# Five PSUM banks instead of three for the scores of the first two attention steps

**Trace summary.** The page is one execution under the profiler, slowest core; times in us unless marked ns, Lnnn a source line. Parts: engine busy times, 40 slices in busy tenths (PEclk is TensorE's granted clock), DMA queues, the critical chain, the costliest instruction groups (busy, mean ns, idle before and its releaser), DMA issues.

```text
span 852.4 us, 22266 instructions
## 1 busy us (share of the span) xinstructions
PE 814.2 (96%) x7570; PEld 550.2 (65%) x7570; DVE 724.2 (85%) x1814; ACT 555.8 (65%) x1158; POOL 477.4 (56%) x591
## 2 busy tenths in 40 slices
PE   3879999999999999999999999999999999999997
PEld 2334545454544555555544567899989999999996
DVE  7878999999999999999999648877687777777788
ACT  2157988888888888888978654455455454555432
POOL 6113334436667666776757773415555655645677
PEclk9569999999999999999999999999999999999999
DMA  7655455646565555556462111435555555554198
GB/s 203 148 132 124 115 132 119 139 120 143 132 153 144 136 139 130 147 122 159 115 158 60 42 41 57 148 100 153 167 163 168 172 150 178 164 170 151 58 321 274
DMA packets 107806, 120.31 MB, mean 141 GB/s; under 512 B 12944, under 2 KB 82640, under 8 KB 107696
## 3 DMA queue, kind: packets, MB, share of 16 engines
q1 hardware_dynamic: 97984, 99.87, 44.2%
q0 software_dynamic: 8640, 18.24, 6.2%
q10 hardware_dynamic: 1072, 0.79, 0.3%
HBM read 68.94 MB, written 49.11 MB: 138 GB/s over the span
## 4 chain that ended last, share of the span: by engine, by line
PE 78%; DVE 12%; POOL 4%; issue 4%; ACT 1%; DMA 1%; DVEq 0%; SPq 0%; POOLq 0%
PE ps_o L882 14%; PE ps_s L848 14%; PE ps_s L1017 10%; PE ps_turn L1034 6%; PE ps_o L1034 6%; PE ps_st L1034 5%; DVE neg_max L1332 5%; PE ps_st L1017 3%; PE ps_st L871 3%; PE ps_shared L835 3%; PE ps_turn L822 2%; PE ps_turn L826 2%; PE ps_shared L994 2%; PE ps_turn L894 2%; PE ps_shared L917 1%
## 5 line engine op out<-in xcount | busy, mean ns | idle before, releaser
L1332 DVE TENSOR_REDUCE neg_max<-ps_s 128x2 f32<-128x512 f32 x512 | 336.3, 677 | 23.3 <-PE ps_s L848 19.6
L1112 ACT ACTIVATE prob_place<-ps_st 128x512 f32<-128x512 f32 x512 | 293.2, 601 | 53.6 <-PE ps_st L871 49.4
L784 POOL DMA_INDIRECT pair_rows<-y_place,mark_row x142 | 136.5, 961 | 128.4 <-DVE mark_row L1568 70.7
L848 PE MATMUL ps_s<-k_place,place 48*128 48x256 bf16 x1024 | 183.0, 283 | 18.6 <-DVE neg_max L1332 10.3
L871 PE MATMUL ps_st<-place,k_place 51*128 51x256 bf16 x1024 | 180.2, 276 | 0.2
L704 POOL DMA_INDIRECT slot_rows<-row_place,choice_row x128 | 126.3, 987 | 45.9 <-issue 35.1
L1184 ACT ACTIVATE k_place<-prob_place 128x512 f32<-128x512 f32 (+1 forms) x144 | 82.7, 602 | 98.7 <-DVE prob_place L1544 97.4
L848 PEld LDWEIGHTS ps_s<-k_place,place 48*128 48x128 bf16 x1024 | 66.3, 95 | 122.3 <-issue 55.8
L882 PE MATMUL ps_o<-prob_place,v_aug 128*32 128x256 f32 x2048 | 145.2, 391 | 0.0
L1544 DVE TENSOR_SCALAR prob_place<-ps_s 128x512 f32<-128x512 f32 (+1 forms) x162 | 104.2, 654 | 9.2 <-ACT k_place L1184 2.3
L1017 PE MATMUL ps_s<-xT_parts,fc_parts 128*128 128x512 f32 (+1 forms) x351 | 83.7, 382 | 0.0
(11 more groups left out here) (187 smaller groups left out, 1409.9 us busy)
## 6 DMA issues: line engine op xcount, KB each, us to landing
k_parts<-qk_place SPq DMA_DIRECT2D x93, 128.0 KB
place<-q_parts SPq DMA_DIRECT2D x62, 192.0 KB, 3.6
k_place<-k_parts SPq DMA_DIRECT2D x62, 192.0 KB, 4.2
place<-in_w_fc SPq DMA_DIRECT2D x39, 256.0 KB, 3.0
place<-in_w_proj SPq DMA_DIRECT2D x39, 256.0 KB, 3.0
place<-slot_rows SPq DMA_DIRECT2D x32, 272.0 KB, 2.9
q_parts<-qk_place SPq DMA_DIRECT2D x32, 192.0 KB
q_parts<-qk_place SPq DMA_DIRECT2D x32, 128.0 KB
```

The source lines that it names most:

```text
L784: pool.indirect_dma_start(out=pair_rows, out_offset=bass.IndirectOffsetOnAxis(mark_row[:, j % V, q:q + 1], 0), in_=y[:, j % V, q, :], in_o ...
L848: done = pe.matmul(ps_s[S_BANK[h]][:, q, :], q_stack[part, b % U, h // 2, q * P:(q + 1) * P], k_stack[part, b % U, h // 2, :], start=True, ...
L1112: act.activation(probs[:, other(h) % 8, :, :], ps_st[h % 2][:, :, :], ACT.Exp, scale=SCALE).then_inc(exp_done, 1)
L1332: dve.tensor_reduce(neg_max[:, b % 2, :, h], ps_s[S_BANK[h]][:, :, :], AX.X, ALU.max, negate=True).then_inc(max_done, 1)
```

**Starting point.**

| | before |
|---|---|
| median of 3 runs | 854.59 us |
| profiled execution | 854.48 us, span 852.4 us |
| TensorE (PE) busy | 814.2 us, 96% |
| VectorE (DVE) busy | 724.2 us, 85% |
| ScalarE (ACT) busy | 555.8 us, 65% |
| GpSimd (POOL) busy | 477.4 us, 56% |
| mean granted TensorE clock | 0.975 |
| row maxima on VectorE | 512 of 677 ns, 336.3 us |
| scores on TensorE | 1024 matmuls, 183.0 us |

**Computes.**

```python
x = x + attention(layernorm(x))     # x: 32 x 256 x 128, 16 heads of depth 8
# scores = einsum('bhqd,bhkd->bhqk', q, k) / sqrt(8); softmax over k; times v; times wo; plus bo
x = x + moe(layernorm(x))           # 8 experts, the best 2 of each token, d_ff 512, and a shared expert
```

**Modification.** For the steps 0 and 1, down to head 9 of step 1 (the first 26 heads), the bank is the running number of the head modulo 5, over the three `ps_s` banks and the two `ps_st` banks. The heads after that go back to the old scheme of three. The wait of each score is worked out from the last earlier head in the same bank. The first transposed score waits until the first 26 maxima are taken. All other work, and its order on each engine, stays.

```diff
-    S_AGO = [next(n for n in range(1, H) if S_BANK[h - n] == S_BANK[h]) for h in range(H)]
+
+    ALONE = 10
+
+    def score_bank(b, h):
+        return (H * b + h) % 5 if H * b + h < H + ALONE else S_BANK[h]
+
+    def maxima_before(b, h):
+        n = H * b + h
+        return next((m + 1 for m in range(n - 1, max(-1, n - H), -1) if score_bank(m // H, m % H) == score_bank(b, h)), 0)
...
-        ps_s = [s_bank[n][:, :].rearrange("p (q t) -> p q t", q=QB) for n in range(3)]
+        ps_s = [a[:, :].rearrange("p (q t) -> p q t", q=QB) for a in s_bank + st_bank]
...
-                wait(pe, max_done, H * b + h + 1 - S_AGO[h])
+                wait(pe, max_done, maxima_before(b, h))
...
-                done = pe.matmul(ps_s[S_BANK[h]][:, q, :], q_stack[part, b % U, h // 2, q * P:(q + 1) * P],
+                done = pe.matmul(ps_s[score_bank(b, h)][:, q, :], q_stack[part, b % U, h // 2, q * P:(q + 1) * P],
...
                     if b == 0:
                         pe.wait_ge(rows_filled[0], 1)
+                        pe.wait_ge(max_done, H + ALONE)
...
-                dve.tensor_reduce(neg_max[:, b % 2, :, h], ps_s[S_BANK[h]][:, :, :], AX.X, ALU.max,
+                dve.tensor_reduce(neg_max[:, b % 2, :, h], ps_s[score_bank(b, h)][:, :, :], AX.X, ALU.max,
```

**Outcome.** Change in run time: -0.17%.

| | before | with the change |
|---|---|---|
| median (21 runs each) | 854.89 us | 853.36 us |
| lowest to highest | 852.18 to 856.13 us | 850.91 to 854.12 us |
| profiled execution, span | 854.48 us, 852.4 us | 852.55 us, 850.5 us |
| recorded mean granted clock of it | 0.975 | 0.997 |

The ratio is 0.9983, 95% interval 0.9975 to 0.999: 1.45 us faster (0.0017 x 854.89), within 0.9 to 2.1 us. The gain is small but clear of the measurement.

A forecast was written before the change was run, and what follows sets the result against it. VectorE was taken to bound the first two steps; 0.6 us from the second and 0 to 0.2 from the first made about 0.7, about 0.5 kept after half clock: 854.6 - 0.5 = 854.1 us, range 852.5 to 855.7 (8 in 10).

The forecast's parts named there:

- VectorE bounds these steps, and what can be won is its own idle time: First two steps, about 20 to 48 us: VectorE busy 12.01 and 11.90 of 14 us, idle 1.99 and 2.10 us.
- The 1.18 us that TensorE waits at 34.39 us is idle time of an engine that does not set the pace there: Second-step score: TensorE's 1.18 us wait for maxima, which two more banks remove, was taken as not setting the pace.
- The second step wins 0.6 us, 0.90 at most: Second step: maxima's turn moves up 0.54 us plus 0.36 us won before it; 0.6 us after semaphores and copies.
- The first step wins nothing to 0.2 us: First step: scores after the fourth wait for their stack from DRAM and projections, unmoved by banks; 0 to 0.2 us gained.
- Half of the gain is lost again at half clock if the clock comes back at the same instant: Step three, starting about 0.7 us earlier at half clock with TensorE full: 0.35 to 0.7 us kept, about 0.5.
- an earlier rise: TensorE's granted clock rises earlier because its work is bunched: about 852.5 us; no chance of its own given.
- The way to slower: Bunched TensorE work: clock rises later or falls again as at 64 us; 4 us more at half clock cost 2, 856.6 us.

The follow-up runs named there:

- the repeat: The change, unchanged, run again on another chip against the kernel before: 853.32 us against 854.78 us, ratio 0.9976.
- the partial edits: Four kernels with the change in part or with one wait put back, timed on one chip against the kernel before: 852.98 to 854.51 us against 854.91 us.

**Why the prediction was right, and which of its steps were off.**

It forecast 854.1 us, within 0.2%, with 0.5 us gained; 853.36 us was measured, in its range of 852.5 to 855.7 us, 1.45 us below the kernel before. The direction and the place of the gain were right, the size was not: nearly three times the 0.5 us was won. The range was 3.2 us wide, mostly for the clock's sake, so that the time fell inside says little of the sum behind the 0.5 us. That the gain stayed within 0.2% is in part luck: it was 0.17%, with an interval of 0.10 to 0.25%, and 0.24% in the repeat.

The main cause of the gain is one wait. In the scheme of three banks the numbering wraps between the steps: head 15 of step 0 and head 1 of step 1 share a bank, with one head between them. So TensorE held head 1, and behind it in its order the turn of the next input, v, the turn of the maxima, the two projections and head 9, for which VectorE then stood idle. With five banks head 1 goes out early. From VectorE's subtraction behind the maximum of head 9 in step 0 to the same subtraction in step 1 (interval 1, between the marks of the two steps) it takes 12.63 us in both traces of the change, and 13.80 and 13.81 us in the two of the kernel before. With only the heads 0 and 1 of step 1 moved to the idle banks it takes 13.03 us and the kernel 852.98 us against 854.91 us; with the whole change but head 1 held back until the maxima of step 0 are all taken, 13.61 us and 854.51 us against 854.91 us. So the one wait is worth 0.98 us of the 1.17 us in interval 1. The other 0.2 us stands ahead of the first cast of the maxima, and comes only where the heads 10 to 15 of step 0 have five banks too. This is shown for interval 1. The times of the whole kernel fit it but do not prove it by themselves: the recorded ratio is 0.9989 (0.998 to 0.9997) with head 1 held back, 0.9987 (0.9979 to 0.9996) with five banks in step 1 alone and 0.9989 in step 0 alone, and 0.9979 (0.997 to 0.9989) with the two heads alone, against 0.9983 and 0.9976 for the change.

The Trainium skill says the same of the order ("TensorE: Matmul & The Clock Gate", the part "Step-by-step: what each phase is for": matmuls stay in program order, only weight loads are pulled ahead), and the trace agrees: in the kernel before the turn starts at 34.93 us, 0.54 us after the held score (34.39 us), and with head 1 held back in the change at 34.44 us, again 0.54 us after it.

Point by point:

- "VectorE bounds these steps, and what can be won is its own idle time": right for the most part. Its idle fell by 0.33 us from 20 to 34 us and by 0.60 us from 34 to 48 us, but these stretches end at fixed times and do not hold the same work. In interval 1, which does, the idle fell from 2.10 to 1.38 us, 0.72 of the 1.17 us; the other 0.45 us is in VectorE's recorded busy time, 11.70 against 11.25 us. Maxima that follow one another without a wait overlap in the record and come 0.60 us apart (three in 1.89 us, in the row below), while one that had to wait takes its full 0.69 us. So a wait costs about 0.1 us more than the idle time listed for it; this is an estimate from these two spacings.

```profile
36.59 1.89 DVE L1341 TENSOR_REDUCE neg_max<-ps_s 128x2 f32<-128x512 f32 x3
```

- "The 1.18 us that TensorE waits at 34.39 us is idle time of an engine that does not set the pace there": this step failed. That row was the very wait that mattered. (Its 1.18 us are of the weight load; the matmuls stood idle for 0.71 us.) TensorE's idle was harmless to the maxima of that moment, but the fixed order carried the delay to the turn of the maxima and to head 9. VectorE's wait of 0.99 us before head 9 stayed as long as it was; the whole chain in front of it came earlier.
- "The second step wins 0.6 us, 0.90 at most": mis-sized, 1.17 us were measured. The cap added the 0.36 us that the row before head 2 lists and the 0.54 us between the end of the last part of the maxima and their turn. The traces give three terms: from the mark of step 0 to the first cast of the maxima 0.19 us (5.49 to 5.30), which the cap left out; from that cast to the last part 0.57 us (2.63 to 2.06), of which the wait before head 2 is 0.45 us, more than the 0.36 us listed, and a late head 1 another 0.1 us; and from there to the turn 0.38 us (0.72 to 0.34) of the 0.54 us. That is 1.14 us, and 0.03 more behind them.
- "The first step wins nothing to 0.2 us": 0.23 us in the one trace, at the edge of it, but it stands open as a mean. With three banks in step 0 its mark came at 29.34 to 29.36 us in four traces, with five banks at 29.06, 29.13, 29.55 and 29.98 us, as the stack of the fifth score landed. With five banks in step 0 alone the median was 0.89 us lower, and one trace can't say why.
- "Half of the gain is lost again at half clock if the clock comes back at the same instant": it did not come back at one fixed instant. From the mark of step 1 to that of step 3 the two traces of the change take 30.34 and 31.61 us, those of the kernel before 30.98 and 31.19 us. In both traces of the change the clock came back ahead of step 2's turn of the maxima, in the six others behind it; the prediction had named an earlier rise as a way to about 852.5 us. In the repeat a longer second fall took the time back.
- The way to slower, a clock that stays down for longer at its second fall, was seen (that 31.61 us), but in one of two executions of the same kernel, and it did not turn the sign.

The medians of these runs of 11 and 12 executions do not follow the order that interval 1 shows: two heads alone have the lowest, and five banks in step 0 alone came out 0.89 us below the kernel before. Most runs have some executions near 852 us among those near 855. Grouped afterwards, and so only as a check, by the recorded clock of each execution: those below 0.999 have medians of 853.54 us for the change (9 of 12 executions) against 854.85 us for the kernel before (20 of 23); and against 854.91 us (33 of 35) 853.89 us for step 1 alone (10 of 11), 853.92 us for the two heads (5 of 11), 854.61 us for the one wait put back (9 of 12) and 854.66 us for step 0 alone (6 of 11). The gains are 1.31, 1.02, 0.99, 0.30 and 0.25 us, against 1.17, 0.95, 0.77, 0.19 and -0.02 us in interval 1: the same order. The grouping was chosen after the times were seen, so it supports the account and does not show it. The kernel before against itself gives 0.22 us this way (854.63 against 854.85), which is the error to allow, so the 0.25 us of step 0 alone is no finding. Five of its 11 executions stood at 0.999 or more, which is what drew its plain median down.

**What to carry to other kernels.**

Where buffers are taken by the head's number within a step, look at the wrap: the uses of a buffer can be as close as two heads there (head 15 and head 1 here, and head 13 and head 15 before them), and one such wait holds everything that stands behind it in TensorE's order. Before calling an engine's wait harmless, follow what stands behind it in its order to the next thing that the bounding engine waits for. Two buffers at the wrap gave two thirds of the gain in interval 1 that five banks for 26 heads gave. And where a gain is near 1 us, an interval between two marks of the trace tells kernels apart where medians of a dozen runs do not: it repeated within 0.01 us (13.80 and 13.81 us, 12.63 and 12.63 us), and it separates five banks in step 1 alone (12.85 us) from the change with head 1 held back (13.61 us), whose recorded ratios are 0.9987 and 0.9989.

**What the runs showed of the hardware.**

The recorded clock and the durations disagree. In the stretch from 20 to 48 us the kernel before has a recorded clock of 0.50 and with the change 1.00, yet the same two matmuls of a projection take the same time, here in step 1 of the kernel before and then of the change:

```profile
39.08 1.22 PE L822 MATMUL ps_turn<-qk_place,wq_sb 128*128 128x256 f32 x2
```

```profile
37.67 1.22 PE L830 MATMUL ps_turn<-qk_place,wq_sb 128*128 128x256 f32 x2
```

At 2.4 GHz they take 0.70 us (at 69.45 us in the change). So TensorE ran at 1.2 GHz in both, and only the record differs; the repeat of the kernel before also recorded 1.00 there, with the same 1.22 us. The clock of a stretch is best read off a repeated matmul's duration. The Trainium skill warns of it ("TensorE: Matmul & The Clock Gate", the part "Seeing it yourself": the clock gate's trace events on trn2 have been seen to be unreliable), and these traces agree. A recorded mean of 0.975 against 0.997 is therefore no sign of more time at 1.2 GHz: among the 35 executions of the kernel before that were timed beside the partial edits, 11 had a recorded mean below 0.98, at 854.23 to 855.34 us, in the midst of the others. Means of 0.999 or more do go with lower times, 850.83 to 851.46 us for the change (3 of 12) and 852.36 to 853.91 us for the kernel before (3 of 23); none of those was profiled in full, so what differs in them stays open.

The fifth score of step 0 began at 22.60 to 22.62 us in all four traces with three banks in that step, and the mark of the step stood at 29.34 to 29.36 us. This is the row in the kernel before:

```profile
22.61 0.13 PEld L848 LDWEIGHTS ps_s<-k_place,place 48*128 48x128 bf16 x2 [0.53 <-DMA k_place<-k_parts]
```

The row names a DMA, but four starts within 0.02 us fit the wait for its bank better, since the second maximum ends just before (an inference from their agreement). With five banks the fifth score began at 22.32, 22.40, 22.81 and 23.24 us, each time released by a DMA. So the stack had landed by 22.62 us in all four traces with three banks, and in two of the four with five. Whether that is chance, or five banks in some way move its landing, the runs do not tell.
